# Weighted rows tile by tile in a fused four-layer graph network

## The diff under test

Each instruction that made the weighted rows of a step (896 columns) becomes seven, one for each tile of 128 edges (128 columns). In the joined stage they stand in turn with the rank products and the additions, in the attentions all seven stand at the step's beginning, where the one stood. All waits on `msg_ready` are scaled by G. The waits for the rows and for the buffer stand before the first of the seven. The gather_sum stages of layer 3 are left as they are.

```diff
                 def rows_back(w):
                     if w >= 3:
-                        sp.wait_ge(msg_ready, w - 2)
+                        sp.wait_ge(msg_ready, G * (w - 2))
...
                 def sums(w):
                     pe.wait_ge(hot_ready, w + 1)
-                    pe.wait_ge(msg_ready, w + 1)
+                    pe.wait_ge(msg_ready, G * (w + 1))
...
-                def message(w):
-                    dve.wait_ge(rows_in[w % 3], 16 * (w // 3 + 1))
-                    if w >= 2:
-                        dve.wait_ge(summed, w - 1)
-                    dve.tensor_tensor(msg[:, w % 2].rearrange("p g (h d) -> p (g h) d", h=heads),
-                                      rows[:, w % 3].rearrange("p g (h d) -> p (g h) d", h=heads),
-                                      over_tiles(alpha[:, w * G * heads:(w + 1) * G * heads], D // heads),
+                def message_tile(w, j):
+                    if j == 0:
+                        dve.wait_ge(rows_in[w % 3], 16 * (w // 3 + 1))
+                        if w >= 2:
+                            dve.wait_ge(summed, w - 1)
+                    t = w * G + j
+                    dve.tensor_tensor(msg[:, w % 2, j, :].rearrange("p (h d) -> p h d", h=heads),
+                                      rows[:, w % 3, j, :].rearrange("p (h d) -> p h d", h=heads),
+                                      over_tiles(alpha[:, t * heads:(t + 1) * heads], D // heads),
                                       ALU.mult).then_inc(msg_ready, 1)
...
-                    if 0 <= n - 1 < R:
-                        message(n - 1)
                     for j in range(G):
+                        if 0 <= n - 1 < R:
+                            message_tile(n - 1, j)
                         if n + 1 < R:
                             rank_tile(n + 1, j)
                         if base is not None:
...
# attend, GpSimd
-                        pool.wait_ge(msg_ready, g - RING + 1)
+                        pool.wait_ge(msg_ready, G * (g - RING + 1))
# attend, TensorE
-                    pe.wait_ge(msg_ready, g + 1)
+                    pe.wait_ge(msg_ready, G * (g + 1))
# attend, ScalarE
-                        act.wait_ge(msg_ready, (n - 1) * CG)
+                        act.wait_ge(msg_ready, (n - 1) * CG * G)
# attend, VectorE
-                    r = rows[:, g % RING, :, 0:heads * C].rearrange("p g (h d) -> p g h d", h=heads)[:, :, :, 0:D // heads]
-                    w = of_group(alpha, g).rearrange("p g (h o) -> p g h o", o=1).to_broadcast([P, G, heads, D // heads])
-                    dve.tensor_tensor(msg[:, g % 2].rearrange("p g (h d) -> p g h d", h=heads), r, w,
-                                      ALU.mult).then_inc(msg_ready, 1)
+                    for j in range(G):
+                        r = rows[:, g % RING, j, 0:heads * C].rearrange("p (h d) -> p h d", h=heads)[:, :, 0:D // heads]
+                        dve.tensor_tensor(msg[:, g % 2, j, :].rearrange("p (h d) -> p h d", h=heads), r,
+                                          over_tiles(of_group(alpha, g)[:, j, :], D // heads),
+                                          ALU.mult).then_inc(msg_ready, 1)
```

## The program it belongs to

```python
# layer 0, 8 heads, summed over the edges of a source node
out = jax.ops.segment_sum(attn[:, :, None] * v[col], row, num_segments=n)
# layer 1, 4 heads; layer 2, one head; summed over the edges of a destination node
out = jax.ops.segment_sum(alpha[:, :, None] * x_l[s], d, num_segments=N)
out = jax.ops.segment_sum(alpha[:, None] * h[src], dst, num_segments=N) + bias
```

## The kernel as it stood

| | us |
|---|---|
| median of 3 runs | 9199.86 (9184.37 to 9201.4) |
| the profiled execution | 9199.1 |
| its span | 9197.4 |
| busy: PE / VectorE / ScalarE / GpSimd | 5523.9 / 5117.4 / 2273.5 / 6165.3 |
| granted TensorE clock, mean | 0.661 |

### Profiler output for the unedited kernel

The page is one execution under the profiler, slowest core; times in us unless marked ns, Lnnn a source line. Parts: engine busy times, 40 slices in busy tenths (PEclk is TensorE's granted clock), DMA queues, the critical chain, the costliest instruction groups (busy, mean ns, idle before and its releaser), DMA issues. The chain is left out here.

```text
span 9197.4 us, 124032 instructions
## 1 busy us (share of the span) xinstructions
PE 5523.9 (60%) x32296; PEld 4892.2 (53%) x32296; DVE 5117.4 (56%) x14717; ACT 2273.5 (25%) x4142; POOL 6165.3 (67%) x6249
## 2 busy tenths in 40 slices
PE   6777756777719998025777755777733333333334
PEld 5666646777717777025666644666623333333333
DVE  7666653444479998044777753444554444444445
ACT  0111111111117776022444433444420000000000
POOL 2777755777717777756777727777637777577774
PEclk8555558888857777557888865555555555655556
DMA  1000006777716665015554533333311111111111
GB/s 30 2 2 2 2 19 188 209 210 210 210 37 161 164 162 139 2 43 145 138 136 133 140 36 79 78 79 79 65 34 53 52 53 53 55 52 53 53 52 46
DMA packets 877286, 793.86 MB, mean 86 GB/s; under 512 B 310468, under 2 KB 752200, under 8 KB 876542
## 3 DMA queue, kind: packets, MB, share of 16 engines
q1 hardware_dynamic: 535552, 375.25, 16.0%
q0 software_dynamic: 211680, 354.89, 14.7%
q10 hardware_dynamic: 129688, 59.67, 2.3%
HBM read 694.58 MB, written 94.60 MB: 86 GB/s over the span
## 5 line engine op out<-in xcount | busy, mean ns | idle before, releaser
L1426 PE MATMUL sum_ps_sum<-sum_hot,sum_msg 128*128 128x128 f32 x3528 | 842.2, 432 | 1413.8 <-DVE acc L1395 1362.2
L1426 PEld LDWEIGHTS sum_ps_sum<-sum_hot,sum_msg 128*128 128x128 f32 x3528 | 771.4, 330 | 1484.7 <-DVE acc L1395 1426.7
L558 POOL DMA_INDIRECT payload_dst<-place_dst_pay,place_dst_at_i x882 | 926.4, 1050 | 354.3 <-issue 305.2
L443 POOL DMA_INDIRECT payload_src<-load_src_pay_slot,load_src_at_i x882 | 862.4, 978 | 438.3 <-issue 275.8
L1370 POOL DMA_INDIRECT sum_rows<-x_table,dst_other x882 | 843.5, 956 | 440.9 <-issue 268.5
L1071 POOL DMA_INDIRECT scores_rows<-kv_table,scores_idx x882 | 833.8, 945 | 402.4 <-issue 253.5
L1495 POOL DMA_INDIRECT attend_rows<-h_table,dst_other x882 | 878.1, 996 | 300.6 <-issue 268.6
L1370 POOL DMA_INDIRECT sum_rows<-conv_table,dst_other x882 | 845.4, 958 | 347.9 <-issue 268.5
L1495 POOL DMA_INDIRECT attend_rows<-xl_table,dst_other x882 | 875.5, 993 | 295.7 <-issue 267.0
L1568 PE MATMUL attend_ps_sum<-attend_hot,attend_msg 128*128 128x128 f32 x3528 | 690.3, 366 | 393.8 <-DVE acc L1730 348.1
L1555 PE MATMUL attend_ps_x<-attend_win,attend_hot_t 128*128 128x136 f32 (+1 forms) x3528 | 775.8, 329 | 225.9 <-DMA attend_rows<-xl_table,dst_other 162.5
(11 more groups left out here) (441 smaller groups left out, 13696.1 us busy)
## 6 DMA issues: line engine op xcount, KB each, us to landing
attend_win<-xr_table SPq DMA_DIRECT2D x882, 68.0 KB
scores_win<-q_table ACTq DMA_DIRECT2D x882, 64.0 KB
spill<-scores_rows SPq DMA_DIRECT2D x126, 448.0 KB
place_dst_key_all<-key_rows_dst SPq DMA_DIRECT2D x126, 448.0 KB
place_dst_rows<-spill SPq DMA_DIRECT2D x126, 448.0 KB
attend_rel_all<-rel_flat_dst SPq DMA_DIRECT2D x252, 224.0 KB
place_dst_low_all<-low_rows_dst SPq DMA_DIRECT2D x126, 224.0 KB
payload_src<-load_src_pay_slot,load_src_at_i POOLq DMA_INDIRECT x882
```

The lines of the kernel that those rows point to most:

```text
L443: pool.indirect_dma_start(o.payload, bass.IndirectOffsetOnAxis(ap=at_i[:, s, j:j + 1].bitcast(U32), axis=0), pay_slot[:, s, j, :], None).t ...
L558: pool.indirect_dma_start(o.payload, bass.IndirectOffsetOnAxis(ap=at_i[:, t:t + 1].bitcast(U32), axis=0), pay[:, t, :], None).then_inc(sca ...
L1426: mm = pe.matmul(ps_sum[:, n, j, :], msg[:, n, j, :], hot[:, n, j, :], start=True, stop=True)
```

## Forecast, written ahead of the run

GpSimd's scatters and gathers were taken to set the pace of the joined stage and attentions, so VectorE's added time cost 0 us there; 6 us in the attentions' last steps on 9199.9 gave 9206 us, range 9188 to 9224.

## Timing with the edit

Run time went down by 0.99%.

| | us |
|---|---|
| before, median (6 runs) | 9189.3 (9184.37 to 9201.4) |
| after, median (6 runs) | 9100.84 (9097.66 to 9104.55) |
| ratio | 0.9901, 95% interval 0.9889 to 0.9914 |
| span of the profiled execution, before and after | 9197.4 and 9100.3 |

The changed kernel is 1% faster (88 us at the medians), though VectorE does more: its busy time went from 5117.4 to 5263.2 us. GpSimd's went down from 6165.3 to 6069.0 us, with the same 6249 instructions.

A forecast was written before the change was run, and what follows sets the result against it.

The forecast's parts named there:

- VectorE gets 0.4 us more in each step: Joined stage and attentions: seven products at 0.20 us, 1.40 us in all, replace one wide product of 1.01 us.
- In the joined stage 50 us more of VectorE's time lie inside the slack behind GpSimd: Joined stage: 126 x 0.4 = 50 us of added VectorE work fits in 345 us of slack, 0 us at the end.
- Half of 13 us is seen after the last gathers: Attentions, 16 steps each after the last gather: of 13 us added VectorE time about half counts, 6 us.
- In the joined stage and in the bodies of the attentions the change is worth 0 us: Joined stage's 345 us of slack and the attentions' 9.07 us of gathers a step absorb VectorE's added time: 0 us.
- The way to a slower result: rows freed later hold gathers back by 10 to 15 us: Attentions: tail steps carry all 13 us and gathers wait 10 to 15 us more, giving 9225 us; slower had chance 0.15.

## Review

### Why the prediction was wrong

The forecast was 6 us slower, from a base of 9199.9 us (the median of three runs; six gave 9189.3); measured was 9189.3 to 9100.8 us, 88 us faster. The main cause: GpSimd sets the pace of the joined stage and of both attentions with 882 indirect DMA instructions each, and one that starts while VectorE multiplies two tensors in SBUF is held until that product ends. The product of 896 columns held VectorE for 1.01 us, one of 128 columns for 0.20 us. With narrow products GpSimd's busy time fell by 30.6 us in the joined stage, and by 28.5 and 36.9 us in the attentions, 96 us in the two profiled executions, which are 97 us apart.

For the attentions this is shown by an added pair: one more wide product with both inputs in SBUF, behind the seven narrow ones, brought the gathers' busy time back from 847.0 and 841.2 us to 891.3 and 882.5 us, while a reduction of nearly the same length with one input left it at 842.5 and 842.0 us. The time that the gathers of both attentions took beyond 0.944 us each was 88 us with one product a step, 45 us with two and 23 us with seven, close to what a loss that goes with the square of a product's length gives (49 and 24). (That this 88 equals the kernel's gain is chance.)

For the joined stage there is the trace: of the 119 scatters that started in a wide product 117 took over 1.1 us, 67 us beyond the median in all. Those that started in a narrow one after the change were 9 us beyond it. But the starts had moved: scatters that started in the bf16 comparison of 896 columns now lost 24 us, where they had lost 4, and those in the rank products 16 us instead of 10. So the whole excess of the scatters fell from 81 to 47 us only. With narrow products in this stage alone the kernel was 28 us faster. No run added a wide product or a reduction here.

- *VectorE gets 0.4 us more in each step.* Right. Seven narrow products took 1.41 us from the first start to the next instruction's start, against 1.01.
- *In the joined stage 50 us more of VectorE's time lie inside the slack behind GpSimd.* Right. VectorE's last product started at 3707.8 instead of 3654.0 us, and the stage ended earlier all the same.
- *Half of 13 us is seen after the last gathers.* Not refuted, but the near hit says little: from the last gather of an attention to the next stage's first one it took 184.5 and 175.1 us instead of 181.2 and 173.4, 5 us in all, where 6 were counted. With the joined stage alone changed, and so nothing in these steps, it took 6 us more than before as well, and with the attentions alone changed 12 us more.
- *In the joined stage and in the bodies of the attentions the change is worth 0 us.* This is the step that failed. The prediction found that GpSimd sets the pace and waits for nobody (1.5 us), and took its pace of 1.30 us a gather for GpSimd's own. It asked what VectorE's longer work does to VectorE's end, and not what VectorE's instructions do to GpSimd's. The term put at 0 us was worth 96 us of GpSimd's time. Nothing in the sum could make the kernel faster.
- *The way to a slower result: rows freed later hold gathers back by 10 to 15 us.* GpSimd's wait for weighted rows in the attentions rose from 1.5 to 4.9 us, no more.

The rows that the prediction quoted held the clue. The gathers' line said 940/944/1872 ns for minimum, median and maximum, and the page gave a mean of 993. 882 x (993 - 944) ns are 43 us of gathers longer than they need to be, in a stage that GpSimd paces; for the scatters 882 x (1050 - 959) ns are 80 us. The next question was which VectorE instruction each long one overlapped. A stage with equally wide products shows why the mean must be looked at and not only the width: in the sums of layer 3 the gathers' mean is 956 to 958 ns, since there each product waits for the last gather of its group: 223 of the 252 products start after the next gather has, by 0.07 us at the median.

The changes to one part at a time do not add up to the whole: the joined stage alone gave 28 us, the attentions alone 43, both 88. The same code of the attentions had gathers of 878.1 and of 866.2 us in two kernels, so the 17 us that are missing are of the size of such shifts; that they are nothing more was not tested.

The Trainium skill's page "SBUF — State Buffer", section "Who interferes with whom", says that a VectorE instruction with two inputs in SBUF contends with a GpSimd instruction that reads SBUF, that a reduction never does on this chip, and that whichever comes first keeps the pair of SBUF ports that the two engines share for its whole instruction. The traces agree where VectorE comes first: 1.68 us for a gather inside a product, 0.94 us inside a reduction. They do not show the reverse: the 60 wide products of the second attention before that started while a gather was under way took 1.08 to 1.12 us, hardly longer than their median of 1.09 us. The same section has a product of two tensors not stalling DMAs; for these indirect ones, which take their indices from SBUF, the measurement says otherwise.

### What to carry to other kernels

Where GpSimd's indirect DMAs pace a stage, compare their mean with their median: the difference, times their number, is time that something else takes from them, and the timeline names the VectorE instruction that they start in. Cutting a product of two SBUF tensors into pieces then pays although VectorE gets more to do (0.4 us a step here), as long as VectorE is not what the stage waits for: a useless reduction of 1 us a step in the attentions left the gathers as short and still cost 57 us. In the attentions two pieces took away half of the held time for about 0.06 us of VectorE's time a step, seven took away three quarters.

### What the runs showed of the hardware

- An indirect DMA instruction of GpSimd that starts within a VectorE product with both inputs in SBUF is held until the product's end and then takes about 0.82 us (in the second attention of the kernel before, start offset and duration together gave 1.90 to 1.92 us for 79 gathers, with products of 1.09 us). One that started before the product is not touched (0.94 to 0.95 us), nor was one that started in the product's first 0.036 us (6 cases, 0.94 to 0.95 us). The products suffer little: all took 1.08 to 1.17 us.
- A reduction of 896 columns with one SBUF input holds nobody (151 gathers started inside one, the longest took 0.95 us). Nor does a product of 0.69 us with one input in SBUF, one in PSUM and its output in SBUF (62 scatters, 0.95 to 0.96 us).
- A hold can pass on: a gather that started in a narrow product directly ahead of a wide one took 2.13 us.
- The bf16 comparison of 896 columns from two SBUF tensors (0.68 us) holds scatters too. In the joined stage of the changed kernel scatters that started in it took up to 1.45 us; before, 117 of the 133 scatters of over 1.1 us (1.56 us at the median) had started in the weighted product.
